# Second attention's first two pairs projected together, first group's keys copied by one engine, value-bias products in another place

**Trace summary.** The page is one execution under the profiler, slowest core; times in us unless marked ns, Lnnn a source line. Parts: engine busy times, 40 slices in busy tenths (PEclk is TensorE's granted clock), DMA queues, the critical chain, the costliest instruction groups (busy, mean ns, idle before and its releaser), DMA issues.

```text
span 235.9 us, 4638 instructions; the slowest of 8 cores (231.3 to 235.9 us)
## 1 busy us (share of the span) xinstructions
PE 215.2 (91%) x1704; PEld 146.1 (62%) x1704; DVE 144.8 (61%) x335; ACT 117.0 (50%) x196; POOL 106.9 (45%) x159
## 2 busy tenths in 40 slices
PE   6899689899999999998779789999999999989995
PEld 6775465554544654446757576757767667655885
DVE  2797959996987787412554534656548474625561
ACT  2226232485765756867158424545355553545061
POOL 8672655999920003900431008174371825532062
PEclk9999979999999999999999958999999999999999
DMA  6999401010011000000000000244262533510001
GB/s 129 269 257 289 152 1 46 3 33 11 4 43 37 3 0 0 3 0 3 1 0 0 3 0 3 11 34 33 14 43 13 40 20 29 33 15 0 3 0 47
DMA packets 9607, 9.57 MB, mean 41 GB/s; under 512 B 1328, under 2 KB 7472, under 8 KB 9456
## 3 DMA queue, kind: packets, MB, share of 16 engines
q1 hardware_dynamic: 9584, 9.27, 22.2%
HBM read 6.31 MB, written 0.26 MB: 28 GB/s over the span
## 4 chain that ended last, share of the span: by engine, by line
PE 46%; issue 16%; POOL 15%; SPq 8%; DVE 8%; DMA 4%; ACT 2%; POOLq 0%
PE bank L755 7%; PE bank L720 6%; PE bank L764 6%; POOL a_probs L596 6%; POOL a_probs L588 5%; DMA b_q<-b_k 4%; POOL a_probs L580 3%; PE bank L949 3%; PE bank L841 2%; SPq L428 2%; PE bank L726 1%; PE bank L985 1%; SPq L390 1%; PE bank L777 1%; PE bank L708 1%
## 5 line engine op out<-in xcount | busy, mean ns | idle before, releaser
L1368 DVE TENSOR_REDUCE a_neg_max<-bank 128x1 f32<-128x512 f32 x64 | 41.9, 683 | 10.1 <-PE bank L720 9.8
L1159 ACT ACTIVATE a_probs<-bank 128x512 f32<-128x512 f32 x64 | 36.3, 600 | 18.3 <-PE bank L755 17.3
L1224 ACT ACTIVATE a_probs<-bank 128x1024 f32<-128x1024 f32 (+1 forms) x24 | 22.1, 951 | 25.3 <-PE bank L949 24.6
L580 POOL TENSOR_SCALAR_AFFINE_SELECT a_probs<-a_probs 128x256 f32<-128x256 f32 (+1 forms) x24 | 11.3, 487 | 50.7 <-ACT a_probs L1224 50.7
L553 POOL TENSOR_TENSOR f_rstd<-f_var,minus_half 128x2 f32<-128x2 f32 x8 | 5.5, 707 | 48.0 <-DVE f_var L1415 48.0
L1489 DVE TENSOR_REDUCE a_neg_max<-bank 128x2 f32<-128x768 f32 (+1 forms) x16 | 17.4, 1091 | 9.5 <-PE bank L917 9.5
L960 PE MATMUL bank<-a_probs,x_all 128*64 128x512 f32 (+3 forms) x128 | 20.8, 445 | 0.0
L726 PE MATMUL bank<-a_select 128*128 128x256 f32 x126 | 20.2, 291 | 0.0
L726 PEld LDWEIGHTS bank<-a_select 128*128 128x128 f32 x126 | 18.3, 194 | 2.7 <-ACT a_select L1240 0.8
L764 PE MATMUL bank<-a_probs,a_v_stack 128*32 128x512 f32 x128 | 17.9, 604 | 0.7 <-ACT a_probs L1159 0.7
L449 POOL TENSOR_TENSOR a_rstd<-a_ve,minus_half 128x4 f32<-128x4 f32 x8 | 8.5, 1067 | 14.2 <-DVE a_ve L1319 14.1
(11 more groups left out here) (199 smaller groups left out, 516.7 us busy)
## 6 DMA issues: line engine op xcount, KB each, us to landing
x_all<-in_x_all SPq DMA_DIRECT2D x3, 512.0 KB, 8.8
a_probs<-b_recip_den SPq DMA_DIRECT2D x48, 32.0 KB, 3.4
b_raw<-in_wqk_b SPq DMA_DIRECT2D x1, 1024.0 KB, 15.1
wide_consts<-in_wide SPq DMA_DIRECT2D x1, 704.0 KB, 11.8
x_all<-in_x_all SPq DMA_DIRECT2D x2, 256.0 KB, 3.7
fc_q<-in_fc_q SPq DMA_DIRECT2D x2, 256.0 KB, 12.3
b_raw<-in_wv_b SPq DMA_DIRECT2D x1, 512.0 KB, 11.4
b_wo<-in_wo SPq DMA_DIRECT2D x1, 512.0 KB, 12.1
```

What stands on the lines that cost most here:

```text
L580: last = nc.gpsimd.affine_select(out=to, in_=to, compare_op=ALU.is_ge, fill=0.0, base=0, pattern=[[0, 4 // len(blocks)], [1, P]], channel_ ...
L1159: nc.scalar.activation(PR[kt][:, p, :], score_bank(n)[:], ACT.Exp, scale=SCALE_A).then_inc(exp_done, 1)
L1224: nc.scalar.activation(to, src, ACT.Exp, scale=SCALE_B).then_inc(b_exp, 1)
L1368: nc.vector.tensor_reduce(NMW[g % 2][:, qt, 32 * p:32 * p + 1], pM[n % 3][:], AX.X, ALU.max, negate=True)\
```

**Starting point.**

| | before |
|---|---|
| time, median of 3 runs | 236.48 us (235.21 to 237.24) |
| profiled execution, time / span of its slowest core | 237.64 / 235.9 us |
| spans of cores 0 to 7 | 235.9, 231.9, 234.6, 231.7, 232.9, 231.3, 232.3, 231.8 us |
| mean granted TensorE clock, cores 0 and 2 / the others | 0.978 / 0.993 |
| busy: TensorE, VectorE, ScalarE, GpSimd | 215.2, 144.8, 117.0, 106.9 us |

**Reference program.**

```python
x = x + attn_a(layernorm(x))   # 16 heads of 8, rotary, attention over heads
x = x + ffn(layernorm(x))      # ffn: norm with gamma, beta; dequantized fc1, silu, fc2
x = x + attn_b(layernorm(x))   # 16 heads of 64, causal, biases bq, bk, bv, bo
x = x + ffn(layernorm(x))      # same weights
# ffn(x) = x + 0.5 * (silu(norm(x) @ w1 + b1) @ w2 + b2)
```

**Modification.** Five things are moved. Pairs 0 and 1 of the second attention are both projected before the maxima of pair 0, whose banks change, and value products come between the maxima. Pairs 2 and 3 of the first group's keys are copied by ScalarE, as 0 and 1 already were. The eight value-bias products move from steps 31 to 38 of the loop to steps 67 and 69, into another bank, where filler products stood. The first attention's output is normalized in one VectorE operation and turned by sixteen small products (instead of four operations and four transposes), at other steps; the rows of the projection weight are permuted on the host to suit. In the feed-forward part, operations are reordered, the second product of the first half is cut in two, and the table for silu is loaded at step 64.

```diff
         RDA = sb("a_recip_den", [P, TT, GP], F32)
-        OX = sb("a_o_rows", [ROWS, GP, TOK, DA], F32)
+        ON = sb("a_o_rows", [P, GP, TT * DA], F32)
         OCT = sb("a_o_cols", [P, N], F32)
...
         POOL_FROM = 3
-        FILL = {UNITS + 3: 6, UNITS + 5: 10, UNITS + 7: 6}
+        BIAS = {UNITS + 3: range(0, 3), UNITS + 5: range(3, NP)}
+        FILL = {UNITS + 7: 6}
         FFN_STEP = 41
...
+        def after_group(k, steps):
+
+            return at_step(k, (20 if k >= UNITS else 22) + steps)
+
         def score_bank(n):
...
-            return (bM, bL, bS)[part] if i == 0 else bM
+            return (bL, bS, bL)[part] if i == 0 else bM
...
                     sp.wait_ge(s_filled, GP * TT)
-                for p in range(GP) if g else (2, 3):
+                for p in range(GP):
                     rows = slice(32 * p, 32 * p + 32)
...
             sp.dma_start(WQK[:], d["wqk_b"]).then_inc(b_w_in, 16)
-            for g in range(NG):
+            for g in range(1, NG):
                 copy_pairs(g)
...
                 pool.wait_ge(F.xn_ready, F.count(layer, c))
+                if (layer, c) == (0, 1):
+                    pool.wait_ge(F.ht_lo, F.count(layer, c))
                 nc.gpsimd.tensor_tensor(F.XR[c][:], F.XN[c][:], B2H[:].unsqueeze(1).broadcast_to([P, TU, P]), ALU.add)\
...
             roots(0, 1)
+            root3(0, 0)
             residual(0, 1)
-            root3(0, 0)
             bias_out(0, 0)
...
                 tokens = slice(qt * P, (qt + 1) * P)
-                if n < 2 * TT:
+                if g == 0:
                     pe.wait_ge(pair_copied, p + 1)
                 else:
-                    pe.wait_ge(pairs_in, 16 * (GP * (g + 1) - 2))
+                    pe.wait_ge(pairs_in, 16 * GP * g)
                 nc.tensor.matmul(pM[n % 3][:], QS[g][:, tokens], KP[g][p], start=True, stop=True).then_inc(max_filled, 1)
...
                     pe.wait_ge(exp_done, n - 3)
-                pe.wait_ge(pairs_in, 16 * (GP * (g + 1) - 2))
+                if g == 0:
+                    pe.wait_ge(pair_copied, GP)
+                else:
+                    pe.wait_ge(pairs_in, 16 * GP * g)
                 nc.tensor.matmul(score_bank(n)[:], KP[g][p][:, kt * P:(kt + 1) * P], QS[g], start=True, stop=True)\
...
                     at = (hl * BPG + bl) * ROWS
-                    last = nc.tensor.transpose(pX[:, at:at + ROWS], OX[:, p].rearrange("r j d -> r (j d)"),
-                                               IDENT[0:ROWS, 0:ROWS])
+                    for m in range(TT):
+                        rows = slice(m * ROWS, (m + 1) * ROWS)
+                        last = nc.tensor.matmul(pX[rows, at:at + ROWS], ON[rows, p, :], IDENT[rows, rows],
+                                                start=True, stop=True)
                 last.then_inc(oc_turned, 1)
...
                 if c == 0:
-                    pe.wait_ge(bias_total, 1)
+                    pe.wait_ge(stacked, 2 * NG)
                 else:
...
-            def fc2(layer, c):
+            def fc2(layer, c, parts=range(FT)):
                 to = F.out_banks[c]
-                for t in range(FT):
+                for t in parts:
                     pe.wait_ge(F.silu_done, F.count(layer, c, FT, t + 1))
...
                                                 start=(t == 0 and k == 0), stop=(t == FT - 1), skip_group_check=True)
-                last.then_inc(F.fc2_done, 1)
+                if FT - 1 in parts:
+                    last.then_inc(F.fc2_done, 1)
...
                 pe.wait_ge(b_w_in, 48)
-                pe.wait_ge(stacked, 2 * NG)
-                nc.tensor.matmul(bank[7][:, 0:P], BVW[:, j, :], WO[:, j, :], start=(j == 0), stop=(j == NP - 1))\
+                pe.wait_ge(exp_done, UNITS)
+                nc.tensor.matmul(pS[1][:, 0:P], BVW[:, j, :], WO[:, j, :], start=(j == 0), stop=(j == NP - 1))\
                     .then_inc(bias_sum, 1)
...
                 pe.wait_ge(wqk_ready, i // 2 + 1)
-                if i > 0:
-                    pe.wait_ge(sm_reduced, 1 if i == 1 else 3 * i)
+                if i == 1:
+                    pe.wait_ge(F.xt_lo, F.count(0, 1))
+                elif i > 1:
+                    pe.wait_ge(sm_reduced, 3 * i)
                 to = projected_b(i, qk)
...
                         pe.wait_ge(b_lo, 2 * i + 2)
+                    else:
+                        pe.wait_ge(F.v_copied, 2 * TU)
                 elif i == 0 and part == 1:
-                    pe.wait_ge(F.v_copied, 2 * TU)
+                    pe.wait_ge(b_lo, 2)
                 elif i == 0:
-                    pe.wait_ge(b_lo, 2)
+                    pe.wait_ge(sm_reduced, 1)
                 else:
...
                         pv(g, kt)
-                for half in range(2):
-                    if (g := at_step(k, 20 + half)) is not None:
+                if (g := after_group(k, 0)) is not None:
+                    for half in range(2):
                         turn_out(g, half)
-                if (g := at_step(k, 23)) is not None:
+                if (g := after_group(k, 3)) is not None:
                     turn_rows(g)
-                if 0 <= (j := k - (FFN_STEP - 10)) < NP:
-                    sum_bias(j)
+                if k in BIAS:
+                    for j in BIAS[k]:
+                        sum_bias(j)
                 if k in FILL:
-                    keep_busy(FILL[k], pS[1])
+                    keep_busy(FILL[k], pS[0])
                 if k == FFN_STEP + 2:
...
+            fc2(0, 0, range(0, 2))
             project_out(1)
-            fc2(0, 0)
+            fc2(0, 0, range(2, FT))
+            keep_busy(8, pS[0])
             turn_h(0, 1)
-            keep_busy(8, pS[1])
+            keep_busy(8, pS[0])
             for part in range(2):
...
                 fc1_lo(0, 1, part)
+            turn_xt(0, 0)
             fc2(0, 1)
-            turn_xt(0, 0)
             values(0, 0, 0)
+            values(0, 0, 1)
             turn_xt(0, 1)
-            values(0, 0, 1)
             pe.wait_ge(F.xt_hi, F.count(0, 1))
-            project_b(0, 0)
-            project_b(0, 1)
-            values(0, 1, 0)
             pe.wait_ge(masks_set, 9)
...
             pe.wait_ge(ones_set, 3)
-            for part in range(3):
-                smax_unit(0, part)
-            values(0, 1, 1)
+            project_b(0, 0)
+            project_b(0, 1)
             project_b(1, 0)
             project_b(1, 1)
+            smax_unit(0, 0)
+            smax_unit(0, 1)
+            values(0, 1, 0)
+            smax_unit(0, 2)
+            values(0, 1, 1)
             turn_max_b(0)
...
             copy_xt(1, 1)
+            copy_pair(2)
+            copy_pair(3)
             load_table(ACT.Exp)
...
                     copy_out(g)
-                if (g := at_step(k, 24)) is not None:
+                if (g := after_group(k, 4)) is not None:
                     copy_rows(g)
...
                     copy_ht(0, 0)
+                if k == UNITS:
+                    load_table(ACT.Silu)
                 if k == UNITS + 3:
...
                 silu(0, 1, t)
+            turn_hi(0, 0)
             load_table(ACT.Exp)
-            turn_hi(0, 0)
             copy_v(0, 0, 0)
...
             high_b(0, 1)
+            high_b(1, 0)
             copy_v(0, 1, 0)
+            high_b(1, 1)
+            max_rows(0)
             copy_v(0, 1, 1)
-            max_rows(0)
-            high_b(1, 0)
-            high_b(1, 1)
             for i in range(NP):
...
                 wait(dve, oc_turned, g)
-                for m in range(4):
-                    part = slice(32 * m, 32 * m + 32)
-                    dst = OX[:, :, m:TOK:4, :].rearrange("r h k d -> r k h d")
-                    last = nc.vector.tensor_tensor(dst, o[part, :, 0:32].rearrange("p k (h d) -> p k h d", h=GP),
-                                                   RDA[part].unsqueeze(3).broadcast_to([32, 4, GP, DA]), ALU.mult)
-                last.then_inc(o_done, 1)
+                nc.vector.tensor_tensor(ON[:].rearrange("r h (k d) -> r k h d", d=DA),
+                                        o[:, :, 0:32].rearrange("p k (h d) -> p k h d", h=GP),
+                                        RDA[:].unsqueeze(3).broadcast_to([P, 4, GP, DA]), ALU.mult).then_inc(o_done, 1)
...
                 dve.wait_ge(wide_in, 16)
-                nc.vector.tensor_tensor(BOV[:], bank[7][:, 0:P], wide("bo"), ALU.add).then_inc(bias_total, 1)
+                nc.vector.tensor_tensor(BOV[:], pS[1][:, 0:P], wide("bo"), ALU.add).then_inc(bias_total, 1)
...
                     add_max(g)
-                if (g := at_step(k, 21)) is not None:
+                if (g := after_group(k, 1)) is not None:
                     finish(g)
...
                     split_h(0, 0)
-                if k == FFN_STEP + 1:
-                    total_bias()
                 if k == FFN_STEP + 14:
                     set_ones()
+            total_bias()
             x_middle(1)
...
```

(13 more changed lines are left out.)

**Predicted.** TensorE was taken to bound the stretch around the change, then idle waiting for VectorE. Gains of 2.4 (wait), 1.5 (clock) and 2.0 us (start) sum to 5.9 us: 236.5 - 5.9 = 230.6 us, range 227.0 to 235.0.

**Outcome.** Run time went down by 3.7%.

The kernel after takes 227.76 us (median of 4 runs, 227.52 to 228.04), the kernel before beside it 236.86 us (235.21 to 237.65): a ratio of 0.963, with a 95% interval of 0.9588 to 0.9672. The medians lie 9.1 us apart. Ratios leave out slow executions, of which the kernel before had 4 in the 13 beside the first four experiments, three of them at 248 to 254 us with mean clocks of 0.84 to 0.90 on two to four cores of one half of the chip. The profiled execution took 227.52 us, with a span of 225.8 us on its slowest core. The cores now lie close together: 224.5, 225.1, 224.8, 225.1, 225.1, 225.8, 225.1 and 225.1 us.

The account below looks back on a forecast made before the run.

Parts of the forecast that it names:

- The wait: Start of second attention: TensorE waits 2.8 us for VectorE's low parts of pair 1; early projection saves 2.4 us.
- The clock: Behind that idle time: granted clock near 0.5 for six microseconds costs about 2.6 us; 1.5 us counted as gain.
- The key copies: At the start: ScalarE copies remove TensorE's 3.1 us DMA wait; VectorE's reductions catch up only partly; 2.0 us gained.
- Bias products, normalization and turning: Bias products replace fillers; one normalization operation instead of four, against sixteen small products instead of four transposes: zero net.
- The feed-forward order: Before the feed-forward part: thinner filling lowers the clock, 3 us more; with no gain at the start, 239 us.

Follow-up runs that it names:

- the first four experiments: Pair 1 projected late, keys 2 and 3 by DMA, bias products in loop (kernel after): 231.02, 228.70, 228.52 us; 22 fillers in wait (kernel before): 234.01 us.

**Why the prediction was right.**

Predicted were 230.6 us in a range of 227.0 to 235.0 us, and 227.76 us came. The direction and the main mechanism were right; two terms had a wrong size, and the reason given for a third was wrong. The gain was 9.1 us where 5.9 us were counted, and the time fell into the range because the range was 8 us wide. The single parts put back cost 5.9 us together as well, but that is chance: the keys cost 0.9 us where 2.0 us were counted, and two parts counted as nothing cost 1.7 us.

The main cause, the largest of the five parts with 3.3 to 3.4 of the 9.1 us, is that TensorE no longer runs dry at the start of the second attention. Before, it waited 2.8 us for VectorE's low part of pair 1 (the rest that rounding its queries and keys leaves), and behind that wait its granted clock fell from 1.00 to 0.50, the lower of its two levels (1.2 instead of 2.4 GHz). With the projection of pair 1 put back to its old place alone, the kernel after took 231.02 us, 3.3 us more; with it moved forward alone in the kernel before, 3.4 us were gained. With it put back, core 1 took 3.7 us more: 2.1 us on the way to the first scores and 1.6 us behind them, where the clock was at half.

- **The wait: 2.4 of 2.8 us counted.** Right. From the first projection to the first scores, core 1 took 11.2 us before and 9.0 us after, 2.2 us less. VectorE still makes the low parts and the maxima, but now under products that have to be made anyway. What was waited for was a round trip more than VectorE's work: VectorE itself stood idle for 2.33 us before these low parts, until ScalarE, which had the transposed maxima of pair 0 to copy first, had the high part.
- **The clock: 1.5 us counted, because only cores 0 and 2 show a low mean clock and they set the time.** The size was right, the reason not. This step failed: the mean clocks of 0.993 on the other six cores were the very same fall, for about 3.4 us instead of 6.8 us. All eight cores of that trace had it, so all gained by its removal, and not the slowest alone. The low mean of core 2 was not even a longer fall behind this wait, but a second one at the start (clock 0.89 from 20 to 30 us and 0.77 from 30 to 40 us). With the projection put back in the kernel after, the fall came on five cores of eight, which took 97.3 to 97.9 us from the first scores to the end, against 96.2 to 96.3 us on the other three: 1.0 to 1.6 us. Twenty-two products without use, put into the wait of the kernel before, kept the clock at 1.00 on all eight cores there and took 2.0 us off the time (1.1 to 2.9 us); on core 1 the rest of the kernel took 96.2 instead of 97.6 us. The Trainium skill, "TensorE: Matmul & The Clock Gate", Part 1, says that the chip gates this clock to half unless activity keeps it up; these traces agree, at 0.50 and 1.00.
- **The key copies: 2.0 us counted.** Too much by itself: with the DMA put back alone the kernel after took 228.70 us, 0.9 us more. The prediction had VectorE's reductions catch up only partly; where the clock held they caught up nearly or wholly (1.7 us of wait on cores 4 and 7 of the kernel before, first scores at 41.9 and 41.2 us, against 41.3 us on core 1). Late keys hurt the core on which the clock falls as well (with the DMA put back, 1.3 us of wait on core 4, clock 0.86 from 30 to 40 us, span 226.7 us against at most 225.9 us on the others), and the metric takes the slowest of eight: in all four executions that was a core with a mean clock of 0.992 or 0.993. Core 0 of the kernel before, with 3.1 us of wait, started its scores 2.6 us behind core 1.
- **Bias products, normalization and turning: zero net counted.** This step failed too. The first attention's loop, from its first score product to its last, went from 61.3 to 58.6 us on core 1. The bias products left a loop that TensorE bounds for a place where it had been given fillers: put back they cost 0.8 us of time, 1.2 us of the loop. With the normalization's four operations, the four transposes and the old steps put back, the kernel took 0.9 us more and the loop 1.1 us more. The timeline points to the turning products, which now interrupt the large ones once per group instead of twice, rather than to VectorE's operations, as VectorE waited for TensorE in that loop; the two were not measured apart. Counting such exchanges as even left out where the products stand.
- **The feed-forward order**, which the prediction weighed only as a danger, made no difference that the runs show: 227.78 us with it put back. The fall of the clock feared there did not come in the trace (mean clocks of 0.999 and 1.000 on all cores).

What stays open: the parts put back one by one cost 3.3 + 0.9 + 0.8 + 0.9 + 0.0 = 5.9 us, of 9.1 us. Part of this gap may lie in the comparison. The runs with one part put back come from two sets, on two chips, and the kernel after was not timed again beside them; the kernel before was, and took 236.86 us beside the kernel after and 236.42 and 236.05 us beside these sets. By the ratios to it the five parts cost 3.3, 1.1, 0.7, 1.9 and 1.1 us, 8.1 of 8.8 us, each uncertain by 1 to 2 us. On core 1, stretch by stretch, the sum closes nearly: 2.1 and 1.6 us for the projection and the clock behind it, 1.2 and 1.1 us in the loop, 0.1 to 0.3 us for each of three parts up to the first projection, 6.7 us against 6.8 us in all.

The rest lies in what core 1 does not show. The loop took 61.2 or 61.3 us on four cores of the kernel before and 61.7 or 61.8 us on the other four, and 58.6 us on all eight after; what makes the two lengths is not known. And the slowest core was 4.0 us behind core 1 in the trace before, 0.7 us after. Falls of the clock at the start explain much of that, and they became rarer with the keys copied by ScalarE. In the runs without an idle wait at the second attention (projection moved forward, or the wait filled), 25 of 144 cores, counted over all executions, have a mean clock of 0.991 to 0.993 where keys 2 and 3 come by DMA, and 5 of 128 where they do not. They do not all come from late keys: in the kernel before with the twenty-two added products, core 3 began its scores 2.2 us behind core 1 with no wait for keys, its clock at 0.83 from 10 to 20 us. With the DMA and the late projection both put back, 4.9 us were lost, 0.7 us more than by the two alone, which the difference between sets of runs could make as well.

**What to carry to other kernels.**

Where an in-order engine that bounds the kernel waits for a chain on another engine, look for work behind the wait that needs nothing of that chain and issue it first; here the price of the wait was 2.2 us of idle time and, on most cores, 1.0 to 1.6 us of half clock behind it. If there is no such work, products without use in the wait can win back the second part, as they did here. Before counting a move as an even exchange, ask whether the place it leaves is bound by the engine and the place it goes to is not, and how often it breaks a run of large products. Mean clocks near 1 still hide such a fall: 0.993 of 232 us is 3 us at half clock.

**What the runs showed of the hardware.**

- The same wait of 2.8 us lowered the clock on all eight cores of the trace before and on five of eight in two others (the kernel after with the projection put back, and with the DMA of the keys put back too); of two cores with first scores at the same 130.9 us, the one whose clock held ended 1.6 us earlier.
- The fall lasted about 3.4 us on most cores, and about 6.8 us on core 0 of the kernel before and on two cores of the kernel after with projection and DMA put back, behind the same wait (estimates from the mean clocks of windows of 3 us, of which 0.50 is the lowest).
- A large product that follows small ones starts the next one 0.34 us later instead of 0.23 us: on core 1 of the kernel after, four large products behind the turning products start at 65.04, 65.38, 65.61 and 65.84 us.
- Sixteen 32x32 products took little more of TensorE than four 32x128 transposes: 1.4 us busy for 96 instructions in three groups after, two for each product, against 1.3 us for 12 before (core 1, 41 to 103 us).
